# New order of the calls on TensorE, VectorE, ScalarE and GpSimd in a fused cross-attention and RWKV layer

## The edit

The four lists of calls get a new order. No function, operand, buffer, semaphore or wait condition is changed. The lists hold the same calls as before; the queues of transfers keep their order. The parts of the diff that matter here (the rest is of the same kind):

```diff
             # TensorE
-            warm(0, 5); v_proj(0); k_proj(0); q_proj(0); k_proj(1); qk(0, 0, 0); qk(0, 0, 1); q_proj(1)
-            tr(0, 0, 0); qk(0, 1, 0); qk(0, 1, 1); tr(0, 0, 1); v_proj(1); qk(0, 2, 0); qk(0, 2, 1)
+            warm(0, 5); k_proj(0); v_proj(0); q_proj(0); v_proj(1); k_proj(1); qk(0, 0, 0); qk(0, 0, 1)
+            q_proj(1); qk(0, 1, 0); tr(0, 0, 0); qk(0, 1, 1); tr(0, 0, 1); qk(0, 2, 0); pv(0, 0); qk(0, 2, 1)
...
-            dec2(0); tr1(1, 1); vrep(0, 0); w1mm(1); vrep(0, 1); gmm(0); w2mm(1, 0); w2mm(1, 1); w2mm(1, 2)
-            w2mm(1, 3); vrep(0, 2); w2mm(1, 4); v1mm(1); vrep(0, 3); dec1(1); k1mm(1); r1mm(1); dec2(1)
-            vrep(1, 0); rukmm(0); vrep(1, 1); gmm(1); vrep(1, 2); acc(0, 0); acc(0, 1); vrep(1, 3); wob(0, 0)
-            wob(0, 1); varg(0, 0); varg(0, 1); rukmm(1); wob(1, 0); wob(1, 1); wo1(0, 0); acc(1, 0); acc(1, 1)
+            dec2(0); vrep(0, 0); w1mm(1); vrep(0, 1); gmm(0); vrep(0, 2); w2mm(1, 0); w2mm(1, 1); w2mm(1, 2)
+            w2mm(1, 3); vrep(0, 3); w2mm(1, 4); v1mm(1); dec1(1); k1mm(1); r1mm(1); dec2(1); vrep(1, 0)
+            rukmm(0); wob(0, 0); vrep(1, 1); gmm(1); vrep(1, 2); acc(0, 0); acc(0, 1); vrep(1, 3); varg(0, 0)
+            wob(0, 1); varg(0, 1); rukmm(1); wob(1, 0); wob(1, 1); wo1(0, 0); acc(1, 0); acc(1, 1); tr2(0, 0)
...
             # VectorE
-            k_ev(0); kbdf(0, 0); v_ev(0); softmax(0, 0, 0); softmax(0, 0, 1); softmax(0, 1, 0)
-            softmax(0, 1, 1); k_ev(1); softmax(0, 2, 0); softmax(0, 2, 1); kbdf(1, 0); o_ev(0, 0)
+            k_ev(0); v_ev(0); kbdf(0, 0); k_ev(1); kbdf(1, 0); softmax(0, 0, 0); softmax(0, 0, 1)
+            softmax(0, 1, 0); softmax(0, 1, 1); softmax(0, 2, 0); v_ev(1); softmax(0, 2, 1); softmax(0, 3, 0)
...
-            mixes(1, 0); mixes(1, 1); mixes(1, 2); outer(0, 2); ggate(0); scan(0, 1); outer(0, 3); decp(1)
-            scan(0, 2); scan(0, 3); outer(1, 0); bonusf(0); scan(1, 0); outer(1, 1); scan(1, 1); outer(1, 2)
-            ggate(1); scan(1, 2); outer(1, 3); xhgf(0, 0); scan(1, 3); gate(0, 0); bonusf(1); receive(1, 3)
+            outer(0, 2); mixes(1, 0); mixes(1, 1); mixes(1, 2); outer(0, 3); scan(0, 1); decp(1); ggate(0)
+            scan(0, 2); scan(0, 3); outer(1, 0); scan(1, 0); outer(1, 1); bonusf(0); scan(1, 1); outer(1, 2)
+            scan(1, 2); ggate(1); outer(1, 3); xhgf(0, 0); scan(1, 3); gate(0, 0); bonusf(1); receive(1, 3)
...
             # ScalarE
-            q_ev(0); eye(0); q_ev2(0); expo(0, 0, 0); expo(0, 0, 1); pt_ev(0, 0, 0); eye(1); q_ev2(1)
+            eye(0); q_ev(0); q_ev2(0); expo(0, 0, 0); eye(1); expo(0, 0, 1); pt_ev(0, 0, 0); q_ev2(1)
...
-            decf(1); k1f(1); r1f(1); wf(1); ge(1); gatef(1); gatew(0); squareg(0, 0); squareg(0, 1); gatew(1)
+            mixb(1, 3); gatef(0); mixb(1, 4); dece(1); v1f(1); decf(1); k1f(1); r1f(1); wf(1); gatew(0); ge(1)
+            squareg(0, 0); squareg(0, 1); gatef(1); rsqrtg(0, 0); rsqrtg(0, 1); gatew(1); rsqrt2(0, 0)
...
             # GpSimd
-            kbdg(0, 1); kbdg(0, 2); xbf(0); kbdg(0, 3); row2f(0); meanf(0); xbf(1); row1f(0); w1fold(0)
-            meanf(1); kbdg(1, 1); kbdg(1, 2); kbdg(1, 3); add_x(0, 1); add_x(0, 2); add_x(0, 3); row1f(1)
-            e0f(0); e0f(1); restf(0); rk1f(0); s8uf(0); restf(1); row2f(1); add_x(0, 4); receivep(0, 0)
-            gatep(0); add_x1(1); add_x(1, 1); add_x(1, 2); add_x(1, 3); add_x(1, 4); receivep(0, 1)
-            receivep(0, 2); receivep(0, 3); gatep(1); rk1f(1); receivep(1, 0); receivep(1, 1); receivep(1, 2)
-            outp(0, 0); outp(0, 1); outp(1, 0)
+            kbdg(0, 1); meanf(0); kbdg(0, 2); xbf(0); kbdg(0, 3); w1fold(0); row1f(0); kbdg(1, 1); kbdg(1, 2)
+            kbdg(1, 3); e0f(0); row2f(0); xbf(1); add_x(0, 1); restf(0); add_x(0, 2); add_x(0, 3); add_x(0, 4)
+            row1f(1); rk1f(0); s8uf(0); meanf(1); receivep(0, 0); e0f(1); gatep(0); add_x1(1); restf(1)
+            add_x(1, 1); add_x(1, 2); add_x(1, 3); add_x(1, 4); receivep(0, 1); rk1f(1); receivep(0, 2)
+            receivep(0, 3); gatep(1); receivep(1, 0); receivep(1, 1); receivep(1, 2); row2f(1); outp(0, 0)
+            outp(0, 1); outp(1, 0)
```

More of the change, by code:

```diff
@@ L577, in warm @@
                 pe.wait_ge(S["zeros"], 1)
-            warm(0, 5); v_proj(0); k_proj(0); q_proj(0); k_proj(1); qk(0, 0, 0); qk(0, 0, 1); q_proj(1)
-            tr(0, 0, 0); qk(0, 1, 0); qk(0, 1, 1); tr(0, 0, 1); v_proj(1); qk(0, 2, 0); qk(0, 2, 1)
-            tr(0, 1, 0); pv(0, 0); tr(0, 1, 1); qk(0, 3, 0); qk(0, 3, 1); tr(0, 2, 0); qk(1, 0, 0); qk(1, 0, 1)
-            tr(0, 2, 1); pv(0, 1); tr(0, 3, 0); qk(1, 1, 0); qk(1, 1, 1); pv(0, 2); tr(0, 3, 1); tr(1, 0, 0)
-            qk(1, 2, 0); pv(0, 3); qk(1, 2, 1); tr(1, 0, 1); wo(0, 0); wo(0, 1); centerw(0); tr(1, 1, 0)
@@ L584, in _ @@
-            qk(1, 3, 0); tr(1, 1, 1); pv(1, 0); tr1(0, 0); tr(1, 2, 0); qk(1, 3, 1); tr1(0, 1); pv(1, 1)
-            tr(1, 2, 1); w1mm(0); tr(1, 3, 0); pv(1, 2); tr(1, 3, 1); w2mm(0, 0); w2mm(0, 1); w2mm(0, 2)
-            w2mm(0, 3); pv(1, 3); w2mm(0, 4); wo(1, 0); dec1(0); wo(1, 1); v1mm(0); k1mm(0); r1mm(0); tr1(1, 0)
-            dec2(0); tr1(1, 1); vrep(0, 0); w1mm(1); vrep(0, 1); gmm(0); w2mm(1, 0); w2mm(1, 1); w2mm(1, 2)
-            w2mm(1, 3); vrep(0, 2); w2mm(1, 4); v1mm(1); vrep(0, 3); dec1(1); k1mm(1); r1mm(1); dec2(1)
@@ L589, in _ @@
-            vrep(1, 0); rukmm(0); vrep(1, 1); gmm(1); vrep(1, 2); acc(0, 0); acc(0, 1); vrep(1, 3); wob(0, 0)
-            wob(0, 1); varg(0, 0); varg(0, 1); rukmm(1); wob(1, 0); wob(1, 1); wo1(0, 0); acc(1, 0); acc(1, 1)
-            tr2(0, 0); varg(1, 0); wo1(0, 1); varg(1, 1); fkmm(0, 0); wo1(1, 0); wo1(1, 1); tr2(0, 1)
-            frmm(0, 0); fvmm(0, 0); tr2(1, 0); frmm(0, 1); tr2(1, 1); fkmm(0, 1); fkmm(1, 0); frmm(1, 0)
-            frmm(1, 1); fkmm(1, 1); fvmm(0, 1); fvmm(1, 0); fvmm(1, 1)
+            warm(0, 5); k_proj(0); v_proj(0); q_proj(0); v_proj(1); k_proj(1); qk(0, 0, 0); qk(0, 0, 1)
@@ new lines, in _ @@
+            q_proj(1); qk(0, 1, 0); tr(0, 0, 0); qk(0, 1, 1); tr(0, 0, 1); qk(0, 2, 0); pv(0, 0); qk(0, 2, 1)
+            tr(0, 1, 0); qk(0, 3, 0); tr(0, 1, 1); qk(0, 3, 1); qk(1, 0, 0); qk(1, 0, 1); tr(0, 2, 0); pv(0, 1)
+            tr(0, 2, 1); qk(1, 1, 0); tr(0, 3, 0); qk(1, 1, 1); pv(0, 2); tr(0, 3, 1); qk(1, 2, 0); tr(1, 0, 0)
+            qk(1, 2, 1); pv(0, 3); centerw(0); tr(1, 0, 1); wo(0, 0); wo(0, 1); tr(1, 1, 0); pv(1, 0)
+            tr(1, 1, 1); qk(1, 3, 0); qk(1, 3, 1); tr(1, 2, 0); tr1(0, 0); tr1(0, 1); pv(1, 1); tr(1, 2, 1)
@@ new lines, in _ @@
+            w1mm(0); tr(1, 3, 0); pv(1, 2); tr(1, 3, 1); w2mm(0, 0); w2mm(0, 1); w2mm(0, 2); w2mm(0, 3)
+            pv(1, 3); w2mm(0, 4); wo(1, 0); dec1(0); wo(1, 1); v1mm(0); k1mm(0); r1mm(0); tr1(1, 0); tr1(1, 1)
+            dec2(0); vrep(0, 0); w1mm(1); vrep(0, 1); gmm(0); vrep(0, 2); w2mm(1, 0); w2mm(1, 1); w2mm(1, 2)
+            w2mm(1, 3); vrep(0, 3); w2mm(1, 4); v1mm(1); dec1(1); k1mm(1); r1mm(1); dec2(1); vrep(1, 0)
+            rukmm(0); wob(0, 0); vrep(1, 1); gmm(1); vrep(1, 2); acc(0, 0); acc(0, 1); vrep(1, 3); varg(0, 0)
@@ L595, in _ @@
+            wob(0, 1); varg(0, 1); rukmm(1); wob(1, 0); wob(1, 1); wo1(0, 0); acc(1, 0); acc(1, 1); tr2(0, 0)
+            varg(1, 0); wo1(0, 1); varg(1, 1); wo1(1, 0); fkmm(0, 0); wo1(1, 1); tr2(0, 1); frmm(0, 0)
+            fvmm(0, 0); tr2(1, 0); tr2(1, 1); fkmm(0, 1); frmm(0, 1); frmm(1, 0); fkmm(1, 0); frmm(1, 1)
+            fkmm(1, 1); fvmm(0, 1); fvmm(1, 0); fvmm(1, 1)
         @block.vector
@@ L817, in _ @@
             dve.wait_ge(S["zeros"], 1)
-            k_ev(0); kbdf(0, 0); v_ev(0); softmax(0, 0, 0); softmax(0, 0, 1); softmax(0, 1, 0)
-            softmax(0, 1, 1); k_ev(1); softmax(0, 2, 0); softmax(0, 2, 1); kbdf(1, 0); o_ev(0, 0)
-            softmax(0, 3, 0); softmax(0, 3, 1); softmax(1, 0, 0); softmax(1, 0, 1); o_ev(0, 1); v_ev(1)
-            softmax(1, 1, 0); softmax(1, 1, 1); o_ev(0, 2); softmax(1, 2, 0); o_ev(0, 3); softmax(1, 2, 1)
-            residual0(0, 0); spread0(0, 0); ugf(0, 0); residual0(0, 1); x0f(0, 0); spread1(0, 0); spread0(0, 1)
@@ L823, in _ @@
-            ugf(0, 1); normal1(0, 0); x0f(0, 1); spread1(0, 1); o_ev(1, 0); normal1(0, 1); softmax(1, 3, 0)
-            softmax(1, 3, 1); shift1(0); o_ev(1, 1); xxxp(0); xxgp(0); o_ev(1, 2); mixes(0, 0); mixes(0, 1)
+            k_ev(0); v_ev(0); kbdf(0, 0); k_ev(1); kbdf(1, 0); softmax(0, 0, 0); softmax(0, 0, 1)
+            softmax(0, 1, 0); softmax(0, 1, 1); softmax(0, 2, 0); v_ev(1); softmax(0, 2, 1); softmax(0, 3, 0)
+            softmax(0, 3, 1); o_ev(0, 0); softmax(1, 0, 0); softmax(1, 0, 1); o_ev(0, 1); softmax(1, 1, 0)
@@ L825, in _ @@
+            softmax(1, 1, 1); o_ev(0, 2); softmax(1, 2, 0); o_ev(0, 3); softmax(1, 2, 1); residual0(0, 0)
+            spread0(0, 0); residual0(0, 1); spread0(0, 1); ugf(0, 0); ugf(0, 1); x0f(0, 0); x0f(0, 1)
+            spread1(0, 0); spread1(0, 1); o_ev(1, 0); normal1(0, 0); normal1(0, 1); softmax(1, 3, 0)
```

(37 more changed lines are left out.)

## The computation

```python
# layer 0
q, k, v = x @ Wq + bq, ctx @ Wk + bk, ctx @ Wv + bv    # 32 query heads, 8 key/value heads of 8
attn = softmax(q k^T / sqrt(8) + mask)
x = layernorm((attn v) @ Wo + bo + x) * gamma + beta
# layer 1
xn = ln(x); sx = shift(xn)
x5 = xn + sx * (maa_stack + tanh((xn + sx * maa_x) @ maa_w1) @ maa_w2)   # five mixes
w = exp(-exp(time_decay + tanh(x5[1] @ decay_w1) @ decay_w2))
r, k, v = x5[3] @ Wr.T, x5[0] @ Wk.T, x5[2] @ Wv.T
g = silu(x5[4] @ Wg.T)
for t in tokens:                       # per head, state s is 8 x 8
    a = k_t v_t^T;  out_t = r_t (u * a + s);  s = a + w_t * s
x = x + (groupnorm(out) * g) @ Wo.T
xn2 = ln(x); xk, xr = xn2 + shift(xn2) * (maa_k, maa_r)
out = x + sigmoid(xr @ Wr.T) * (square(relu(xk @ Wk.T)) @ Wv.T)
```

## Where the time went without the edit

| what | us |
|---|---|
| median of 3 runs (lowest, highest) | 126.12 (125.99, 126.27) |
| the profiled execution, own time | 126.58 |
| its span, first to last instruction, slowest core (4) | 124.8 |
| spans of the 8 cores (core 5) | 122.9 to 124.8 (123.7) |
| busy: TensorE / its weight loads | 113.8 / 76.5 |
| busy: VectorE | 94.8 |
| busy: ScalarE | 78.2 |
| busy: GpSimd | 58.9 |

### Profiler output for the unedited kernel

How to read it: one execution, slowest core, us unless ns; L and a number is a source line. 1 busy time by engine, 2 the same in 40 slices (tenths; PEclk the granted TensorE clock), 3 DMA queues, 4 the chain that set the end, 5 groups by cost and what they waited for, 6 DMA issues and landing times.

```text
span 124.8 us, 2427 instructions; the slowest of 8 cores (122.9 to 124.8 us)
## 1 busy us (share of the span) xinstructions
PE 113.8 (91%) x874; PEld 76.5 (61%) x874; DVE 94.8 (76%) x188; ACT 78.2 (63%) x198; POOL 58.9 (47%) x66
## 2 busy tenths in 40 slices
PE   6998999999999899799999959898888987999990
PEld 5673766554676587578765636584424843776970
DVE  0023878999889892589839999697999998899642
ACT  0408399658867896976892970464139904778970
POOL 8007195890000000089187999299999930000051
PEclk9999999999999999999999995999999999999999
DMA  4889998000000000000000000000000000000013
GB/s 95 227 249 318 392 308 319 37 0 5 0 3 3 5 0 5 0 0 0 0 8 0 0 0 0 0 0 0 0 5 3 0 3 0 0 0 5 0 42 126
DMA packets 3484, 6.73 MB, mean 54 GB/s; under 512 B 1040, under 2 KB 1936, under 8 KB 3216
## 3 DMA queue, kind: packets, MB, share of 16 engines
q1 hardware_dynamic: 2880, 6.17, 15.3%
q10 hardware_dynamic: 592, 0.41, 1.2%
HBM read 6.05 MB, written 0.52 MB: 53 GB/s over the span
## 4 chain that ended last, share of the span: by engine, by line
PE 37%; DVE 29%; POOL 9%; ACT 9%; DMA 6%; issue 6%; ACTq 1%; DVEq 0%; POOLq 0%
PE bank L283 33%; DMA cst<-consts 6%; POOL wide L1163 6%; DVE wide L752 4%; DVE mx L631 4%; DVE wide L635 3%; DVE wide L743 3%; DVE stat L654 3%; PE bank L346 2%; POOL small L1151 2%; DVE mid L694 1%; DVE mid L682 1%; DVE mid L788 1%; DVE mid L774 1%; POOL mid L1179 1%
## 5 line engine op out<-in xcount | busy, mean ns | idle before, releaser
L283 PE MATMUL bank<-mid,w_sb 128*128 128x256 f32 (+3 forms) x160 | 28.7, 370 | 2.7 <-issue 0.8
L283 PEld LDWEIGHTS bank<-mid,w_sb 128*128 128x128 f32 (+2 forms) x160 | 21.8, 190 | 10.3 <-issue 4.7
L1181 POOL TENSOR_TENSOR mid<-mid,xn 128x512 f32<-128x512 f32 x8 | 9.8, 1235 | 26.0 <-DVE mid L720 25.7
L752 DVE TENSOR_TENSOR_SCAN wide<-bank,wide 128x512 f32<-128x512 f32 x16 | 18.5, 1205 | 0.3
L1163 POOL TENSOR_TENSOR wide<-small,wide 128x1024 f32<-128x1024 f32 x7 | 16.3, 2360 | 0.7 <-DVE wide L752 0.7
L283 PE MATMUL bank<-wide 128*128 128x512 f32 x32 | 16.0, 608 | 0.6 <-ACT wide L860 0.5
L283 PE MATMUL bank<-w_sb,mid 128*128 128x256 f32 x64 | 15.6, 384 | 0.4 <-DVE mid L770 0.3
L283 PEld LDWEIGHTS bank<-w_sb,mid 128*128 128x128 f32 x64 | 11.6, 190 | 3.1 <-ACT mid L961 0.8
L631 DVE TENSOR_REDUCE mx<-bank 128x8 f32<-128x512 f32 x16 | 10.9, 684 | 3.2 <-PE bank L283 3.1
L743 DVE TENSOR_TENSOR wide<-small,bank 128x1008 f32<-128x1008 f32 x8 | 9.5, 1190 | 4.4 <-PE bank L283 4.4
L635 DVE TENSOR_TENSOR wide<-bank,mx 128x512 f32<-128x512 f32 x16 | 11.1, 691 | 1.1
(11 more groups left out here) (110 smaller groups left out, 199.4 us busy)
## 6 DMA issues: line engine op xcount, KB each, us to landing
w_sb<-w SPq DMA_DIRECT2D x1, 1536.0 KB, 14.2
w_sb<-w SPq DMA_DIRECT2D x1, 1120.0 KB, 10.9
small<-cT SPq DMA_DIRECT2D x2, 256.0 KB, 5.1
small<-xT SPq DMA_DIRECT2D x2, 256.0 KB, 6.6
w_sb<-w SPq DMA_DIRECT2D x2, 256.0 KB, 7.3
xb<-xtok SPq DMA_DIRECT2D x2, 256.0 KB, 9.8
out<-mid SPq DMA_DIRECT2D x4, 128.0 KB, 1.7
rowv_sb<-rowv SPq DMA_DIRECT2D x1, 384.0 KB, 8.8
```

The lines of the kernel that those rows point to most:

```text
L283: return nc.tensor.matmul(out, lhsT, rhs, start=start, stop=stop, skip_group_check=True)
L752: v.tensor_tensor_scan(column(T[i]["a"], j), T[i]["bank"][0][:, :], column(T[i]["a"], j), 0.0, ALU.mult, ALU.add).then_inc(S["s"], 1)
L1181: g.tensor_tensor(seqs(T[i]["mix"][n]), seqs(T[i]["mix"][n]), now(T[i]["xn1"][:, :]), ALU.add)\
```

## Expected

Bound by TensorE to about 64 us, then VectorE to about 104 us; 126.12 - 0.2 - 0.5 - 0.1 - 0.2 = 125.1, plus 0.2 put back, gives 125.3 us, between 124.2 and 126.5.

## Timing with the edit

Change in run time: +0.63%.

The kernel became slower. The ratio of the times after to before is 1.0063, with a 95% interval of 1.0039 to 1.0088.

What follows compares the result with a forecast made beforehand.

Steps and rivals of the forecast that it cites:

- The step that failed: Opening premise for the whole kernel: only call order changes, so engines keep their work and only waits between them matter.
- The allowance for waits that return: Whole kernel: 0.2 us put back onto the forecast because some of the removed waits will return elsewhere.
- The start: First score matmul 0.95 us later behind ScalarE's identity copy, TensorE doing v_proj(1) (1.15 us) in the gap: -0.2 us.
- The middle: outer(0, 2) and vrep(0, 3) ahead of group 1's mixes; k1mm(1) sooner, vrep(1, 0) no longer late for VectorE: -0.5 us.
- The gates: Group 0's gate work leaves ScalarE's queue behind gatef(1); worth little because VectorE was nearly full: -0.1 us.
- The clock: Core 4, 72 to 80 us, clock 0.79: vrep(0, 3) moves there; if the fall goes in some runs, median loses 0.2 us.
- The tail: End of the kernel, whose stages merely swap places: counted 0.
- The way to the other side: wob(0, 0) ahead of vrep(1, 1) waits for late gatew(0), stalling VectorE before outer(1, 1); with late start unabsorbed, about 126.9 us.

## Looking back

### Why the prediction was wrong

The prediction forecast 125.3 us and a gain; 127.06 us and a loss of 0.63% were measured.

**Main cause.** One stall of 1.04 us between tr1(1, 0), the first transpose of group 1's normalised rows, and vrep(0, 0), the matmul that VectorE's recurrence starts from: that stretch took 1.45 us before and 2.49 us after (medians of the eight cores). Two moves of the change meet there. GpSimd's add_x(0, 4), two operations on 128x512, came forward, onto the two normalisations on VectorE, which then took 2.01 us from start to end instead of 0.94. On TensorE, dec2(0), the 1.03 us of matmuls that make group 0's decay, went behind the second transpose, which waits for the second normalisation, so that it no longer fills the wait. With dec2(0) alone put back the changed kernel took 125.95 us and the stretch 1.63 us, with add_x(0, 4) alone moved later 125.88 and 1.74 us, with both 125.96 and 1.39 us: each alone takes most of the stall away.

**The step that failed** is the first: "each engine keeps its work and time can come only from waits between engines". The calls are the same, but their lengths are not. VectorE's TENSOR_SCALAR of 128x256 took 0.38 to 0.41 us with GpSimd idle, and 0.76 and 1.34 us while a GpSimd TENSOR_TENSOR of 128x512 was running. Each time it ended within 0.2 us of the end of that GpSimd operation (61.83 after 61.68, 63.09 after 62.94 us). The statistics that stand just before (BATCH_NORM_STATS2, 0.43 us, at 60.51 us, beside the same GpSimd operation) were not slowed. The Trainium skill, page "SBUF — State Buffer", section "Who interferes with whom", says that a VectorE tensor_scalar can use the port pair that it shares with GpSimd, that whichever instruction comes first has that pair for its whole length, and that the other one blocks fully. The trace agrees with it in that the end of the GpSimd operation sets the end of the VectorE one. Only 0.15 us lie between the two ends, less than the 0.38 us that the operation takes alone, and no run here says why. The trace before held the warning too: the SCALAR_TENSOR_TENSOR of 128x256 on core 5 took 1.50 us at 56.83 us, beside the first operation of GpSimd's add_x(0, 3), and 0.48 us elsewhere.

```profile
56.83 1.50 DVE L671 SCALAR_TENSOR_TENSOR mid<-mid,stat,rowv_sb 128x256 f32<-128x256 f32 x1
```

```profile
56.78 1.27 POOL L1179 TENSOR_TENSOR mid<-mid 128x512 f32<-128x512 f32 x1
```

**The allowance for waits that return**, 0.2 us, was the term that should have held this; it measured 1.04 us there and 0.29 us more between outer(1, 0) and receive(1, 3), group 1's recurrence (16.35 against 16.06 us). Most of the 0.29 seems to come from VectorE's order on core 5: ggate(1), which stood between outer(1, 2) and scan(1, 2), now stands behind that scan, and scan(1, 2) starts 0.13 us after the outer's end instead of behind useful work; outer(1, 0) to outer(1, 3) grew from 11.48 to 11.69 us. This part was not tried by itself.

**The start**, 0.95 us later for the first score matmul and -0.2 us for TensorE: near in size. On core 4 the matmul moved by 0.95 us beyond the 0.80 us by which the constants came later. The first matmul of group 0's mixes came 0.18 us later than before, but the constants had landed later too: counted from the first operation that uses them it was 35.25 us after against 35.39 before, which is -0.14 us, less than the spread over the cores before (35.11 to 35.98). With the old start in all four lists, and the rest as changed, that time was 36.33 us and the kernel took 127.72 us; as the old start there meets a new order behind it, this shows that the later scores are not the loss, and not what the new start gains.

**The middle**, -0.5 us because vrep(0, 3) and outer(0, 2) go ahead of the mixes: vrep(0, 0) to outer(1, 0) fell from 20.81 to 20.28 us, and the wait before outer(1, 0) from 0.60 to 0.20 us. Right in size. It was not undone alone, but the same 20.3 to 20.5 us stood in every kernel that kept it.

**The gates**, -0.1 us, for group 0's gate work out of ScalarE's queue behind group 1's: nothing of it is seen, as the stretch behind outer(1, 0) grew.

**The clock**, -0.2 us if a fall of the granted clock on a core goes away: it did. Between 72 and 80 us the granted clock was 1.00 (2.4 GHz) on core 4, against 0.79 before. The other runs tell how often it happens. Of the 24 runs of the kernel before that the experiments' ratios rest on, 8 had a core with a mean granted clock of 0.986 over its span, as core 4 in the profile; their median was 127.06 us, that of the other 16 was 126.07 us and that of all 24 was 126.21 us. None of the 36 such runs of the changed kernel and its four variants had one. So the fall cost about 1 us in a third of the runs, and its end gives the median about 0.15 us. That in those 8 runs it lay between 72 and 80 us is not shown, nor that the fuller TensorE there (7.05 of 8 us busy) ended it: core 5 before was as little busy as core 4 (6.25 against 6.40 us) and kept its clock. It happened in some runs only, so its part in the forecast was a guess that came out.

**The tail**, 0: receive(1, 3) to the last VectorE operation took 20.36 and 20.38 us. Right.

**The way to the other side** that was named, wob(0, 0) ahead of vrep(1, 1), did not happen: TensorE waited 0.33 us for ScalarE at 85.95 us, but vrep(1, 1) was through by 88.15 us and outer(1, 1) started at 88.27 us, right behind scan(1, 0).

With either half of the stall undone, the ratios to before are 0.9943 to 0.9960, 0.40% to 0.57% under it, while the prediction gave 0.65% to the whole change. About half of that or more is the clock. Against the 16 runs before without a fall (126.07 us), the runs that these ratios rest on have medians of 125.89 us (dec2(0) put back), 125.85 us (add_x(0, 4) later) and 125.73 us (both), which is 0.14% to 0.27% less; single runs overlap (125.30 to 126.38 us against 125.84 to 126.76 us), so that this small rest is likely and not shown. So even without the stall the new order gained less than the sum said.

### What to carry to other kernels

When an order of calls is changed, lay the new GpSimd and VectorE lists side by side in time and look at which VectorE operations on SBUF alone now fall beside a GpSimd operation: here two of about 0.4 us became 0.76 and 1.34 us. Here the delay cost time only where TensorE's list had nothing ready to put into it, so keep one independent call (here dec2(0), 1.03 us) between two calls that wait on consecutive results of another engine. A planned order must be checked with lengths measured beside each other, not with each operation's length alone. Before a small gain is put down to the order of the calls, compare the granted clocks of the cores in every run: here they explain about half or more of the gain that is left without the stall.

### What the runs showed of the hardware

- A GpSimd operation doubled one short VectorE operation beside it and more than tripled another: TENSOR_SCALAR of 128x256 float32 in SBUF, 0.38 and 0.41 us with GpSimd idle, 0.76 and 1.34 us beside TENSOR_TENSOR of 128x512 (1.27 and 1.18 us). GpSimd's own lengths did not grow: 1.27 and 1.18 us there, and 1.27 and 1.18 us where VectorE was not held.
- VectorE's BATCH_NORM_STATS2 of 128x256 kept its 0.43 us beside the same GpSimd operation.
- In the profile of the kernel before, the granted clock of core 4 was 0.50 (1.2 GHz) between 75 and 76 us, and eight matmuls of 128x256 took 3.65 us there; on core 5, with the clock at 1.00, the same eight took 1.97 us. TensorE of core 4 had been busy 0.64 and 0.46 us in the two microseconds from 72 to 74; core 5, busy 1.51 us from 72 to 74 and 1.21 us from 74 to 76, kept its clock. The rows are of core 4, then core 5:

```profile
74.26 3.65 PE L283 MATMUL bank<-mid,w_sb 128*128 128x256 f32 x8 [0.80 <-issue]
...
74.79 1.97 PE L283 MATMUL bank<-mid,w_sb 128*128 128x256 f32 x8 [0.80 <-issue]
```
